# One step in TensorE's loop: a recurrent kernel with one state buffer and a branch on each side of the propagation

## The chip, the core and the metric

The kernel runs on one core of one Trainium2 chip. The metric is the device time of one execution in microseconds. A core has five engines with an instruction stream each: TensorE (PE; its weight loads stand in the profile as PEld), VectorE (DVE), ScalarE (ACT), GpSimd (POOL) and SyncE (SP, which issues the transfers). They wait for one another by semaphores. Each engine has a sequencer that also carries out branches, register operations and waits that are instructions of their own; these stand in the trace with a q behind the engine's name and are not counted as busy.

## The reference, cut to what matters

Four layers follow one another, each with a residual. B = 2, T = 2048, D = 512; the condition is the initial state of both recurrences.

```python
x = x + rnn(x, cond)        # next_h = tanh(prev_h @ Wh + x_t @ Wx + b), T steps in a row
x = x + x * softmax(<cond, x> / sqrt(D), over the 2 sequences)
x = x + tanh(x @ W_ih.T + cond @ W_hh.T + b_hh + b_ih)
x = x + gru(x, cond)

def step(h, inp):           # of the gru, T steps in a row
    x_t, prop = inp         # prop: every 4th step, except the last
    comb = concatenate([x_t, h])
    z = sigmoid(comb @ Wz + bz)
    r = sigmoid(comb @ Wr + br)
    h_cand = tanh(concatenate([x_t, r * h]) @ Wh + bh)
    h_new = (1.0 - z) * h + z * h_cand
    h_next = where(prop, tanh(h_new @ Wp + bp), h_new)
    return h_next, h_new
```

## The kernel before, in words

Time is cut into 128 chunks of 16 steps (STEPS), a chunk into 4 groups of 4 steps (PROP). The rnn runs 3 chunks (LAG) ahead of the gru, the layers between lie between them, and in steady state one pass i of every engine does one step of the rnn and one of the gru for each of 16 steps. Only what hangs on the state is in the step; what hangs on the input is made a chunk at a time (the projections), goes through DRAM and comes back as seeds, which ScalarE copies into a PSUM bank ahead of the products that are added to it.

TensorE does in a step, in this order: ps_r (state times the weights of r, 64 matmuls), ps_z (48), ps_c (r times state, 64), ps_l (the rnn's, 48); function step. ps_r and ps_c are made in two halves of the feature tiles (halved_product), and the next engine begins on the low half. For ps_z the state is needed as three bf16 parts: VectorE subtracts the top halves twice (split_state, lines 800 and 804). Each product is transposed by VectorE (z_T at line 827; ps_r and ps_c at 741; l_T of the rnn), ScalarE makes the tanh, and VectorE's scan (line 858) makes the new state: (1 - z) h + z c in one pass, low half first. The scan of the low half raises state_ready[0], on which the next step's ps_r waits. After the fourth step of a group the scan writes h_pre instead, TensorE makes the propagation (ps_p, 32 matmuls), VectorE transposes it, and ScalarE writes its tanh as the new state (line 995). GpSimd adds each new state to the output's input (line 399, y) and raises y_ready.

The state has two buffers: a step with even u enters with h_odd and leaves in h_even, one with odd u the other way round (entering and scanned). A scan may write its buffer when the y of the state that lay there is done; split_state waits for that at line 799, with the count t - 1, right behind the wait for state_ready at line 798 and ahead of the subtraction at line 800. The helper after (line 218) is a wait that is left out where the count is not positive. In ScalarE's seed_gate it stands behind the wait for the fetched gate seeds, which is only there in steps with a new piece.

TensorE runs its steady part as a loop with branches of its own. The body is a pair of steps, since the two steps read different buffers (pair_of_steps); its registers even and odd hold the two step counts, which one fused register instruction raises after the first of the four feature tiles of ps_l in the odd step. Line 671 goes back to the pair until the group's four steps are done. Then come the propagation (673), the branch of line 674 (early or late groups of the chunk), that of 676 or 688, and the projection of the group: logits and the rnn's input after the first group, mid after the second, gates after the third, z after the fourth. Lines 682, 686, 692 and 697 go back to the pair. The group behind which a projection stands has its name below. The whole stands three times (full, fed, drain), as the last chunks lack an input; last_chunk is a smaller loop (tail_pair) for the last chunk, behind which the last four steps stand unrolled. The other engines run a loop over chunks with 16 unrolled steps.

## Time and profile before

| | |
|---|---|
| time, median of 3 runs | 7794.21 us (7791.9 to 7794.97) |
| span of the profiled execution | 7788.3 us |
| instructions in it | 1085382 |
| busy: PE, PEld, DVE, ACT, POOL | 98%, 95%, 74%, 59%, 24% |
| granted clock of TensorE, in tenths | 9 (9 or more, the upper level of 2.4 GHz) in every slice but the first, which has 7 |
| DMA, in tenths of 16 engines | 2 in the first slice, 0 behind it; 105.25 MB in all |

The profiled execution is 5.9 us shorter than the median of the runs. Matmuls are pipelined and their ends are modelled, so a matmul row lasts longer than the distance to the next row of its engine; distances are read from start to start. A step is some 3.14 us long, four of them with a propagation and a projection make a group, 512 groups the gru. Times in the timeline are us from the start of the span.

### The profile page before, as it was taken

The page shows a single profiled execution, that of the slowest core. Times are in us where ns is not written, and L with a number is a line of the kernel's source. Part 1 is how long each engine was busy: PE and PEld are TensorE (multiplying, and loading weights), DVE is VectorE, ACT ScalarE, POOL GpSimd, SP SyncE. Part 2 cuts the span into 40 slices and gives each one's busy share as a digit, 9 for nine tenths or more (in the row PEclk, how much of TensorE's full clock was granted, in tenths as well). Part 3 has the DMA queues.
Part 4 walks back from the last instruction along what each step waited for, and adds up shares of the span by engine and source line. Part 5 has one row for each costly group of instructions (what it writes and reads, how often), then busy time and mean ns, then how long its engine had stood idle before and what let it go on. Part 6 is the DMA issues. An engine that isn't in the chain of part 4 may idle for free.

```text
span 7788.3 us, 1085382 instructions
## 1 busy us (share of the span) xinstructions
PE 7651.5 (98%) x492632; PEld 7376.8 (95%) x492632; DVE 5745.9 (74%) x31679; ACT 4597.4 (59%) x27263; POOL 1837.6 (24%) x8079
## 2 busy tenths in 40 slices
PE   5999999999999999999999999999999999999997
PEld 4999999999999999999999999999999999999997
DVE  3777777777777777777777777777777777777776
ACT  2666666666666566666666666666666666666654
POOL 2222222222222222222222222222222222222220
PEclk7999999999999999999999999999999999999999
DMA  2000000000000000000000000000000000000000
GB/s 73 12 12 12 14 12 11 13 12 12 11 14 12 12 13 13 12 11 14 11 12 12 14 12 11 14 11 12 11 14 12 11 13 12 12 11 14 11 11 7
DMA packets 153809, 105.25 MB, mean 14 GB/s; under 512 B 19072, under 2 KB 152576, under 8 KB 152576
## 3 DMA queue, kind: packets, MB, share of 16 engines
q1 hardware_dynamic: 153728, 104.22, 4.4%
q8 instruction: 45, 0.74, 0.0%
q14 instruction: 36, 0.29, 0.0%
HBM read 62.20 MB, written 41.94 MB: 13 GB/s over the span
## 4 chain that ended last, share of the span: by engine, by line
PE 98%; DVE 1%; issue 1%; POOL 0%; ACT 0%; DMA 0%; SPq 0%; POOLq 0%; DVEq 0%
PE ps_r L512 24%; PE ps_c L512 23%; PE ps_l L501 19%; PE ps_z L501 18%; PE ps_mid L479 8%; PE ps_p L490 6%; DVE ps_c L741 0%; DVE l_T L737 0%; PE ps_mid L565 0%; POOL l_state L410 0%; POOL l_state L406 0%; ACT l_state L910 0%; DVE l_pre L786 0%; DMA rnn_h<-w_rnn_h 0%; DVE scan_add L850 0%
## 5 line engine op out<-in xcount | busy, mean ns | idle before, releaser
L512 PE MATMUL ps_c<-c_h,rh 128*2 128x64 f32 x131072 | 2219.3, 219 | 10.0 <-issue 10.0
L512 PEld LDWEIGHTS ps_c<-c_h,rh 128*2 128x2 f32 x131072 | 1888.5, 84 | 11.6 <-issue 11.6
L501 PE MATMUL ps_l<-rnn_h_parts,l_state 128*6 128x128 bf16 x98304 | 1829.9, 220 | 65.7 <-POOL l_state L410 65.2
L966 ACT ACTIVATE r_tanh<-ps_r 128x4 f32<-128x4 f32 x4096 | 710.9, 174 | 1628.2 <-DVE ps_r L741 1552.3
L501 PEld LDWEIGHTS ps_l<-rnn_h_parts,l_state 128*6 128x6 bf16 x98304 | 1536.7, 86 | 101.6 <-ACT ps_l L877 69.9
L741 DVE STREAM_TRANSPOSE ps_r<-ps_r 128x64 f32<-128x64 f32 x4096 | 1087.7, 266 | 403.4 <-PE ps_r L512 303.0
L741 DVE STREAM_TRANSPOSE ps_c<-ps_c 128x64 f32<-128x64 f32 x4096 | 1075.0, 262 | 110.2 <-PE ps_c L512 12.5
L512 PE MATMUL ps_r<-r_h,h_odd 128*2 128x64 f32 x65536 | 1136.8, 219 | 16.5 <-DVE h_odd L858 6.0
L512 PE MATMUL ps_r<-r_h,h_even 128*2 128x64 f32 x65536 | 1103.4, 219 | 14.6 <-DVE h_even L858 11.7
L406 POOL TENSOR_TENSOR l_state<-l_state 128x8 f32<-128x8 f32 x2048 | 415.5, 203 | 2877.2 <-ACT l_state L910 2877.2
L512 PEld LDWEIGHTS ps_r<-r_h,h_odd 128*2 128x2 f32 x65536 | 969.2, 85 | 85.6 <-DVE h_odd L858 33.9
L512 PEld LDWEIGHTS ps_r<-r_h,h_even 128*2 128x2 f32 x65536 | 911.9, 85 | 35.8 <-DVE h_even L858 16.2
L501 PE MATMUL ps_z<-z_h_parts,h_odd 128*6 128x128 bf16 x49152 | 884.9, 219 | 0.0
L501 PE MATMUL ps_z<-z_h_parts,h_even 128*6 128x128 bf16 x49152 | 875.5, 219 | 4.9 <-issue 2.7
L984 ACT ACTIVATE scan_add<-ps_c 128x4 f32<-128x4 f32 x4096 | 689.1, 168 | 321.0 <-DVE ps_c L741 110.9
L501 PEld LDWEIGHTS ps_z<-z_h_parts,h_odd 128*6 128x6 bf16 x49152 | 748.5, 86 | 0.2 <-DVE h_odd L804 0.2
L501 PEld LDWEIGHTS ps_z<-z_h_parts,h_even 128*6 128x6 bf16 x49152 | 738.7, 86 | 5.7 <-issue 3.3
L737 DVE STREAM_TRANSPOSE l_T<-ps_l 128x128 f32<-128x128 f32 x2048 | 649.1, 317 | 102.6 <-PE ps_l L501 100.3
L877 ACT ACTIVATE ps_z<-gates_seeds 128x128 f32<-128x128 f32 x2048 | 576.1, 281 | 160.4 <-DVE z_T L737 21.4
L737 DVE STREAM_TRANSPOSE z_T<-ps_z 128x128 f32<-128x128 f32 x2048 | 649.4, 317 | 4.1 <-PE ps_z L501 4.0
L995 ACT ACTIVATE h_odd<-p_T 128x4 f32<-128x4 f32 x1022 | 155.0, 200 | 751.0 <-DVE p_T L737 751.0
L877 ACT ACTIVATE ps_l<-rnn_seeds 128x128 f32<-128x128 f32 x2048 | 557.7, 272 | 4.5 <-PE ps_mid L529 4.5
(110 smaller groups left out, 10311.0 us busy)
## 6 DMA issues: line engine op xcount, KB each, us to landing
gates_spill<-gates_rows SPq DMA_DIRECT2D x128, 192.0 KB, 2.0
gates_seeds<-gates_spill SPq DMA_DIRECT2D x768, 16.0 KB
x_next<-xT SPq DMA_DIRECT2D x128, 64.0 KB, 1.8
x_mid<-xT SPq DMA_DIRECT2D x128, 64.0 KB, 1.8
rnn_spill<-rnn_rows SPq DMA_DIRECT2D x128, 64.0 KB, 1.6
rnn_seeds<-rnn_spill SPq DMA_DIRECT2D x512, 16.0 KB
gates_seeds<-gates_spill SPq DMA_DIRECT2D x512, 8.0 KB
gates_seeds<-gates_spill SPq DMA_DIRECT2D x256, 32.0 KB
```

The source lines that it names most:

```text
L406: tt(l_state[:, :, 1, :], l_state[:, :, 0, :], top_halves(l_state[:, :, 0, :]), ALU.subtract).then_inc(l_rest_done, 1)
L479: last = nc.tensor.matmul(psum[QUAD * j:QUAD * j + rows, 0:width], stationary(k), weights(k, j), start=(k == 0 and not seeded), stop=(k == ...
L490: last = nc.tensor.matmul(psum[QUAD * j:QUAD * j + B, 0:P], stationary(k), w[:, k, P * j:P * (j + 1)], start=False, stop=(k == KT - 1), sk ...
L501: last = nc.tensor.matmul(psum[QUAD * j:QUAD * j + PARTS * B, 0:P], state_parts(k), w_parts[:, k, j, q, :], start=False, stop=(k == KT - 1 ...
L512: last = nc.tensor.matmul(pair[QUAD * j:QUAD * j + B, n, at:at + W], stationary(k), w[:, k, P * j + W * n:P * j + W * (n + 1)], start=Fals ...
L737: return nc.vector.transpose(tile, psum[:, 0:P])
L741: nc.vector.transpose(pieces[n].rearrange("p k r -> p (k r)"), pair[:, n, at:at + W]).then_inc(T_done[n], 1)
L877: return nc.scalar.activation(psum[:, 0:P], rows, ACT.Copy)
L966: nc.scalar.activation(r_tanh[:, k, :], r_T[n][:, :, 0:B], ACT.Tanh, scale=0.5).then_inc(r_tanh_done[n], 1)
L984: nc.scalar.activation(scan_add[:, k, :, 0], c_T[n][:, :, 0:B], ACT.Tanh).then_inc((c_and_kept_done, c_tanh_high_done)[n], 1)
L995: nc.scalar.activation(part(h_odd, 0, k), p_T[:, k, 0:B], ACT.Tanh).then_inc(state_ready[n], 1)
```

## The change

TensorE's loop body is one step. There is one state buffer h beside h_pre: every step enters with h and, but for the fourth of a group, leaves in h. One register now counts the steps, raised by 1 in each. The branch between early and late groups is taken ahead of the propagation instead of behind it; the propagation stands in both arms, each followed by the second branch. The tail is a loop to the end: the branch behind the group's four steps decides whether a propagation follows, and the last four steps are no longer unrolled.

As the scan at the end of step t now writes over the state of step t - 1, which GpSimd reads for y, VectorE has to wait for that y within step t: the wait for y_ready leaves split_state and stands, with the count t, ahead of the wait for z_product and the transposition z_T.

```diff
@@ -135,7 +135,7 @@
...
         scan_add = sb("scan_add", KT, B, SCAN)
-        h_even, h_odd, h_pre = (sb(n, KT * B * SCAN + PARTS - 1) for n in ("h_even", "h_odd", "h_pre"))
+        h, h_pre = (sb(n, KT * B * SCAN + PARTS - 1) for n in ("h", "h_pre"))
@@ -245,13 +245,7 @@
...
                 return h_pre, h_pre_ready, group(i, u)
-            return h_odd if u % 2 else h_even, state_ready, t + AHEAD + 1
-
-        def entering(u):
-
-
-
-            return h_even if u % 2 else h_odd
+            return h, state_ready, t + AHEAD + 1
@@ -393,10 +387,10 @@
...
                 t = STEPS * (i - LAG) + u
-                h, ready, count = scanned(i, t, u)
+                made, ready, count = scanned(i, t, u)
                 pool.wait_ge(ready[1], count)
                 rows = slice(B * u, B * (u + 1))
-                tt(y[:, :, rows], x3[:, :, rows], part(h, 0), ALU.add).then_inc(y_ready, 1)
+                tt(y[:, :, rows], x3[:, :, rows], part(made, 0), ALU.add).then_inc(y_ready, 1)
@@ -581,11 +575,10 @@
...
-            def step(rnn, gru, t, u, advance=None):
+            def step(rnn, gru, t, advance=None):
...
                 if gru:
-                    h = entering(u)
                     halved_product(ps_r, R_AT, lambda k: part(h, 0, k), r_h, state_ready, t, r_product)
@@ -613,7 +606,7 @@
...
                 for u in range(STEPS):
-                    step(True, False, STEPS * i + u, u)
+                    step(True, False, STEPS * i + u)
                     if i > 0 and u == 3:
@@ -632,20 +625,15 @@
...
             pe.wait_ge(z_weight_parts, SPLIT_OPS)
-            names = ("even", "odd", "stop", "groups", "chunk", "after_logits", "after_mid", "after_gates", "x_due", "seeds_due")
-            even, odd, stop, groups, chunk, after_logits, after_mid, after_gates, x_due, seeds_due = (pe.alloc_register(n) for n in names)
-            turns = {even: AHEAD, odd: AHEAD + 1, stop: AHEAD + PROP, groups: 1, chunk: LAG, after_logits: AHEAD + PROP + 1,
+            names = ("now", "stop", "groups", "chunk", "after_logits", "after_mid", "after_gates", "x_due", "seeds_due")
+            now, stop, groups, chunk, after_logits, after_mid, after_gates, x_due, seeds_due = (pe.alloc_register(n) for n in names)
+            turns = {now: AHEAD, stop: AHEAD + PROP, groups: 1, chunk: LAG, after_logits: AHEAD + PROP + 1,
                      after_mid: AHEAD + 2 * PROP + 1, after_gates: AHEAD + 3 * PROP + 1, x_due: 16 * (LAG + 2), seeds_due: LAG + 1}
...
-            def two_steps_on():
-                pe.reg_add(even, even, 2)
-                pe.reg_add(odd, odd, 2)
-
-            def pair_of_steps(rnn):
-                step(rnn, True, even, 0)
-                step(rnn, True, odd, 1, two_steps_on)
+            def one_step_on():
+                pe.reg_add(now, now, 1)
@@ -665,51 +653,52 @@
...
                 pe.addr_align(256, offset=0, max_nops=0)
-                pe.br(label("pair"))
-                with arm("pair"):
-                    pair_of_steps(rnn)
-                    pe.br_lt(even, stop, on_true=label("pair"), on_false=label("group"))
+                pe.br(label("step"))
+                with arm("step"):
+                    step(rnn, True, now, one_step_on)
+                    pe.br_lt(now, stop, on_true=label("step"), on_false=label("group"))
                 with arm("group"):
+                    pe.br_lt(now, after_mid, on_true=label("early"), on_false=label("late"))
+                with arm("early"):
                     propagation(groups)
-                    pe.br_lt(even, after_mid, on_true=label("early"), on_false=label("late"))
-                with arm("early"):
-                    pe.br_lt(even, after_logits, on_true=label("logits"), on_false=label("mid"))
+                    pe.br_lt(now, after_logits, on_true=label("logits"), on_false=label("mid"))
                 with arm("logits"):
...
                     next_group()
-                    pe.br(label("pair"))
+                    pe.br(label("step"))
                 with arm("mid"):
...
                     next_group()
-                    pe.br(label("pair"))
+                    pe.br(label("step"))
                 with arm("late"):
-                    pe.br_lt(even, after_gates, on_true=label("gates"), on_false=label("last"))
+                    propagation(groups)
+                    pe.br_lt(now, after_gates, on_true=label("gates"), on_false=label("last"))
                 with arm("gates"):
...
                     next_group()
-                    pe.br(label("pair"))
+                    pe.br(label("step"))
                 with arm("last"):
...
                     next_chunk()
-                    pe.br_lt(chunk, last, on_true=label("pair"), on_false=label("done"))
+                    pe.br_lt(chunk, last, on_true=label("step"), on_false=label("done"))
                 nc.switch_bb(label("done"))
...
-                pe.br("tail_pair")
-                with nc.body("tail_pair", valid_engines=[pe.engine]):
-                    pair_of_steps(False)
-                    pe.br_lt(even, stop, on_true="tail_pair", on_false="tail_group")
+                pe.br("tail_step")
+                with nc.body("tail_step", valid_engines=[pe.engine]):
+                    step(False, True, now, one_step_on)
+                    pe.br_lt(now, stop, on_true="tail_step", on_false="tail_group")
                 with nc.body("tail_group", valid_engines=[pe.engine]):
+                    pe.br_lt(now, STEPS * (CHUNKS + LAG), on_true="tail_propagation", on_false="tail_end")
+                with nc.body("tail_propagation", valid_engines=[pe.engine]):
                     propagation(groups)
                     next_group()
-                    pe.br_lt(even, STEPS * (CHUNKS + LAG) - PROP, on_true="tail_pair", on_false="tail_end")
+                    pe.br("tail_step")
                 nc.switch_bb("tail_end")
-                for n in range(2):
-                    pair_of_steps(False)
@@ -728,9 +717,7 @@
...
                 nc.vector.memset(rh[:, k[0]:k[1], :], 0.0).then_inc(rh_ready[n], AHEAD - 1)
-            for h in (h_even, h_odd):
-                last = nc.vector.memset(part(h, 2), 0.0)
-            last.then_inc(h_parts_ready, AHEAD - 1)
+            nc.vector.memset(part(h, 2), 0.0).then_inc(h_parts_ready, AHEAD - 1)
             dve.wait_ge(banks_clear, 4)
@@ -753,7 +740,7 @@
...
             for n, k in enumerate(PIECES):
-                nc.vector.tensor_copy(part(h_odd, 0, k), cond[:, k, :]).then_inc(state_ready[n], AHEAD)
+                nc.vector.tensor_copy(part(h, 0, k), cond[:, k, :]).then_inc(state_ready[n], AHEAD)
@@ -794,9 +781,7 @@
...
                 t = STEPS * (i - LAG) + u
-                h = entering(u)
                 dve.wait_ge(state_ready[1], t + AHEAD)
-                after(dve, y_ready, t - 1)
                 tt(part(h, 1), part(h, 0), part_top(h, 0), ALU.subtract).then_inc(h_rest_done, 1)
@@ -821,8 +806,9 @@
...
                             dve.wait_ge(r_tanh_done[n], t + 1)
-                            nc.vector.scalar_tensor_tensor(rh[:, k, :], r_tanh[:, k, :], 1.0, part(entering(u), 0, k), ALU.add, ALU.mult).then_inc(rh_ready[n], 1)
-
+                            nc.vector.scalar_tensor_tensor(rh[:, k, :], r_tanh[:, k, :], 1.0, part(h, 0, k), ALU.add, ALU.mult).then_inc(rh_ready[n], 1)
+
+                        after(dve, y_ready, t)
                         dve.wait_ge(z_product, t + 1)
@@ -847,15 +833,15 @@
...
                         dve.wait_ge(z_tanh_done, t + 1)
-                        nc.vector.scalar_tensor_tensor(scan_add[:, :, :, 1], z_tanh[:, :, :], 1.0, part(entering(u), 0), ALU.add, ALU.mult).then_inc(c_and_kept_done, 1)
+                        nc.vector.scalar_tensor_tensor(scan_add[:, :, :, 1], z_tanh[:, :, :], 1.0, part(h, 0), ALU.add, ALU.mult).then_inc(c_and_kept_done, 1)
                         transpose_piece(1, c_product, ps_c, C_AT, c_T, c_T_done, t + 1)
-                        h, ready, _ = scanned(i, t, u)
+                        made, ready, _ = scanned(i, t, u)
                         for n, k in enumerate(PIECES):
...
                                 dve.wait_ge(c_tanh_high_done, t + 1)
-                            nc.vector.tensor_tensor_scan(scan_row(h, k),
+                            nc.vector.tensor_tensor_scan(scan_row(made, k),
                                                          scan_mul[:, k, :, :].rearrange("p k b s -> p (k b s)"),
@@ -992,7 +978,7 @@
...
                                     act.wait_ge(p_T_done, group(i, u))
-                                nc.scalar.activation(part(h_odd, 0, k), p_T[:, k, 0:B], ACT.Tanh).then_inc(state_ready[n], 1)
+                                nc.scalar.activation(part(h, 0, k), p_T[:, k, 0:B], ACT.Tanh).then_inc(state_ready[n], 1)
                             seed(ps_p, bias_p[:, :]).then_inc(p_seeded, 1)
```

## Rows read from the trace of the kernel before

**Rows 1.** The page: busy time and the chain that ended last.
```profile
PE 7651.5 (98%) x492632; PEld 7376.8 (95%) x492632; DVE 5745.9 (74%) x31679; ACT 4597.4 (59%) x27263; POOL 1837.6 (24%) x8079
...
PE 98%; DVE 1%; issue 1%; POOL 0%; ACT 0%; DMA 0%; SPq 0%; POOLq 0%; DVEq 0%
```

**Rows 2.** Timeline, steps 2 to 3 of a group: start us, length us, engine, line, operation.
```profile
4023.18 0.86 PE L501 MATMUL ps_l<-rnn_h_parts,l_state 128*6 128x128 bf16 x48
...
4023.86 1.08 PE L512 MATMUL ps_r<-r_h,h_odd 128*2 128x64 f32 x64
...
4024.21 0.21 POOL L399 TENSOR_TENSOR y<-x,h_odd 128x8 f32<-128x8 f32 x1 [1.32 <-DVE h_odd L858]
...
4025.65 0.32 DVE L737 STREAM_TRANSPOSE z_T<-ps_z 128x128 f32<-128x128 f32 x1
...
4026.00 0.28 ACT L877 ACTIVATE ps_z<-gates_seeds 128x128 f32<-128x128 f32 x1
...
4026.32 0.85 PE L501 MATMUL ps_l<-rnn_h_parts,l_state 128*6 128x128 bf16 x48
...
4026.57 0.47 ACT L984 ACTIVATE scan_add<-ps_c 128x4 f32<-128x4 f32 x2
4026.76 0.50 DVE L858 TENSOR_TENSOR_SCAN h_even<-scan_mul,scan_add 128x12 f32<-128x12 f32 x2
...
4027.00 0.46 PE L512 MATMUL ps_r<-r_h,h_even 128*2 128x64 f32 x20
```

**Rows 3.** Timeline, step 4 of the same group and the propagation behind it.
```profile
4028.79 0.32 DVE L737 STREAM_TRANSPOSE z_T<-ps_z 128x128 f32<-128x128 f32 x1
...
4029.20 0.28 ACT L877 ACTIVATE ps_z<-gates_seeds 128x128 f32<-128x128 f32 x1
...
4029.75 0.44 ACT L984 ACTIVATE scan_add<-ps_c 128x4 f32<-128x4 f32 x2
4029.94 0.47 DVE L858 TENSOR_TENSOR_SCAN h_pre<-scan_mul,scan_add 128x12 f32<-128x12 f32 x2
...
4030.18 1.06 PE L490 MATMUL ps_p<-prop_w,h_pre 128*2 128x128 f32 x32
...
4031.06 0.65 PE L479 MATMUL ps_mid<-rcz_x,x_new 128*32 128x128 f32 x16
```

**Rows 4.** Line 218: whole span, then 4028.6 to 4029.6 (ns min/median/max, first and last start).
```profile
L218 DVEq EVENT_SEMAPHORE  x1932: 21/21/21, 121.7 to 7781.7; - x194
L218 ACTq EVENT_SEMAPHORE  x1419: 17/17/17, 35.5 to 7752.3; - x178
...
L218 ACTq EVENT_SEMAPHORE  x1: 17/17/17, 4029.1 to 4029.1; - x1
```

**Rows 5.** Branches of TensorE's sequencer, lines 671 and 674: ns min/median/max, start.
```profile
L674 PEldq COMPARE_BRANCH  x1: 68/68/68, 4000.7 to 4000.7; - x1
...
L671 PEldq COMPARE_BRANCH  x1: 69/69/69, 4014.8 to 4014.8; - x1
...
L674 PEldq COMPARE_BRANCH  x1: 208/208/208, 4015.3 to 4015.3; - x1
...
L671 PEldq COMPARE_BRANCH  x1: 203/203/203, 4023.6 to 4023.6; - x1
```

**Rows 6.** Timeline, TensorE: propagation and projection of the gates group.
```profile
4014.89 1.05 PE L490 MATMUL ps_p<-prop_w,h_pre 128*2 128x128 f32 x32
4015.84 1.94 PE L479 MATMUL ps_mid<-rcz_x,x_new 128*32 128x256 f32 x32
```

**Rows 7.** DMA queues from 268 to 7478 us: packets, MB, share.
```profile
q1 hardware_dynamic: 141624, 87.45, 4.0%
```

**Rows 8.** Timeline, TensorE: entry of a loop copy, then the last four steps.
```profile
7545.52 0.63 PE L512 MATMUL ps_r<-r_h,h_even 128*2 128x64 f32 x32 [1.49 <-issue]
...
7770.37 0.72 PE L512 MATMUL ps_c<-c_h,rh 128*2 128x64 f32 x35 [1.33 <-issue]
...
7780.90 0.28 PE L512 MATMUL ps_c<-c_h,rh 128*2 128x64 f32 x3 [1.74 <-issue]
```

## Prediction

> **What bounds the kernel now.** The page first: TensorE is called busy for 98% of the span and carries 98% of the chain that ended last [rows 1]. That alone would make any added TensorE instruction a loss and any wait on another engine harmless. One step in the timeline says something narrower. In the third step of a group the products follow one another without a gap until ps_l, which starts at 4026.32; the next step's ps_r starts at 4027.00 [rows 2], 0.68 us on, and that start belongs to another engine. VectorE's scan of the state starts at 4026.76 (the row merges its two halves) and TensorE 0.24 us after it; in the next step the scan starts at 4029.94 and TensorE's propagation again 0.24 us after it, at 4030.18, later behind its own work than before [rows 2, 3]. TensorE's start follows the scan. Behind it the reader can follow the chain back on VectorE and ScalarE: scan at 4026.76, tanh of c at 4026.57, copy of the seed for ps_z at 4026.00, transposition z_T at 4025.65 to 4025.97 [rows 2]. So two chains of nearly the same length run beside each other: the TensorE stream, and the way of the state through z_T. A delay in z_T has no cover.
>
> That this is so the next step shows. There ScalarE's copy into ps_z comes 0.09 us behind the end of z_T (4029.11 to 4029.20) where it came 0.03 us behind it in the step before (4025.97 to 4026.00) [rows 2, 3]. What differs is one wait instruction that ScalarE carries there [rows 4]: that seed waits for the fetch of the gate seeds and for z_T, two semaphores. Of the 0.06 us, 0.04 are still there at the scan (1.15 us behind the start of z_T, against 1.11) and at TensorE's next start (1.39 against 1.35) [rows 2, 3].
>
> **The change part by part.** *The wait that moves on VectorE.* The wait for y_ready leaves split_state and goes in front of z_T, with a count one higher. As a wait it costs nothing: GpSimd's sum is done at 4024.42, z_T starts at 4025.65, 1.2 us later [rows 2]. But z_T now waits for two semaphores, y_ready first and z_product second. Where two waits stand before one instruction of this program, the second becomes an instruction of its own: the rows of line 218 (the helper after, which is the second wait both in split_state and in the seeds with a fetch) are EVENT_SEMAPHORE instructions on VectorE and ScalarE [rows 4]. In split_state this second wait was y_ready, long fulfilled, and the first, which is on time, stayed with the operation. In front of z_T the second is z_product, the one that is late. So the wait instruction ends when TensorE's product is done and z_T comes behind it, as the copy of ps_z came behind its wait in the step of rows 3. The price there is 0.06 us; the wait instruction itself takes 21 ns on VectorE against 17 on ScalarE [rows 4], so I scale by 21/17 and take **0.074 us**. Bounds: 0.04, what reached the scan in rows 3, and 0.12, twice ScalarE's price. Nothing is queued behind z_T that could go ahead of it: z_pre, the transposition of c and the scans stand behind it on VectorE, and ScalarE's tanh of z and TensorE's next ps_r wait for them. In split_state nothing is gained, since the subtraction there waits for the scan itself.
>
> The Trainium skill (Advanced Engine Details and Errata, Sequencer Loop) says that other engine instructions can be read and queued while a control instruction runs; by that z_T would stand ready when its wait ends and the price would be near nothing, and the sum that of the first rival below. The later ps_z copy of rows 3 speaks against it.
>
> *Steps.* Three of four steps in a group hand over to the next step's ps_r: 12 in a chunk, 12 x 0.074 = 0.89 us. The fourth hands over to the propagation and is counted with the branches.
>
> *More returns.* The loop now branches back three times in a group where it did once. Cost: none. At the return that exists, the branch starts at 4023.6, 0.4 us after ps_l, and takes 203 ns [rows 5]; ps_l to the next ps_r is 0.68 us (4023.18 to 4023.86), the same as the 0.68 from 4026.32 to 4027.00, where no branch stands [rows 2]. TensorE's work already issued hides it; with the cover gone each would cost up to 0.20 us. One addition per step instead of a fused pair of additions per two steps stands at the same place under the same cover.
>
> *The branch that moves ahead of the propagation.* The comparison that tells early from late groups stood behind the propagation (line 674) and now stands ahead of it; for the late groups (gates, z) it is taken and lasts 208 ns, for the early ones 68 [rows 5]; between two sequencer instructions lie some 0.06 us. In the gates group the branch of line 671 starts at 4014.8, lasts 69 ns, and the propagation starts at 4014.89 [rows 5, 6]: nothing else holds it, so 0.27 us are added. Back come 0.08: the projection followed the propagation by 0.95 us (4014.89 to 4015.84) where 32 such products need 0.88 (4030.18 to 4031.06) [rows 3, 6]. Net 0.19 in this instance; where the branch of 671 is less late, less: I take 0.15. In the z group ps_l starts 0.66 us behind z_T as in rows 2 (4025.65 to 4026.32), so at 4029.45, line 671 is reached 0.42 us later (4023.18 to 4023.6) and ends at 4029.94; with 0.06 + 0.21 + 0.06 the propagation starts at 4030.27 instead of 4030.18: 0.09, and nothing comes back. The early groups pay 0.07 us of the wait and up to 0.13 of the comparison ahead of the propagation and save up to 0.13 behind it: between -0.13 and +0.2, I take -0.03 for both together. Sum of the four: 0.15 + 0.09 - 0.03 = 0.21 us a chunk.
>
> The Trainium skill (Advanced Engine Details and Errata, Control Flow Timing) gives some 108 ns for a comparing branch and 51 for an unconditional one. Here the taken one lasts 208, the one not taken 68 [rows 5]; by the page's figure the late groups would lose about 0.2 us a chunk less, and the total would be some 25 us lower. The trace has the durations, so they are used.
>
> *Code that is fetched.* In steady state nothing is fetched: between 268 and 7478 us the DMA queues hold no packet of kind instruction [rows 7]. TensorE stalls on code only where it enters a loop copy: in the second step of the one at 7539 twice 1.49 us (one of the two rows stands) [rows 8]. That second step is gone from all four loop copies; bounds 0 and 4 x 2.98 us, I take half, 6 us. The last four steps stood unrolled behind the loops and stalled too (1.33 and 1.74 us are the largest of five such waits, some 5.3 together [rows 8]); they now run in the loop that is there. Against it stand three second copies of the propagation. Gain about 11 us, between 0 and 18.
>
> *Sum.* 128 chunks x (0.89 + 0.21) = 141 us, less 11: **+130 us** on a span of 7788.3, so 7918. The median of the runs stands 5.9 us above that span; predicted time **7924 us** (+1.7%).
>
> **The rivals.** *The wait is free, and the time stays (not slower).* If y_ready gets the instruction of its own and z_product stays with z_T, or if z_T starts as soon as its wait ends, VectorE's chain is as before. It decides below about 0.01 us a step, the little by which TensorE is not the bound. For it: the y sum is 1.2 us early. Against it: line 218 is the second wait on both engines [rows 4]. Then only the branches remain, 128 x (0.15 + 0.09 - 0.13) = 14 us, less 11: 7797 us.
>
> *The change frees TensorE (faster).* As before, and the late comparison is covered as the returns are, while the early groups keep their 0.13 us: -17 us, code -18: 7759 us. Against it: line 671 ends as the propagation starts [rows 5, 6].
>
> *The returns show.* If the issue ahead of TensorE isn't rebuilt in a loop of one step, the two new returns of a group cost 0.20 us each, of which VectorE's delay hides 0.07: 512 x 2 x 0.13 = 133 us more, 8057 us. Against it: the existing return is covered after one step that followed on another without a branch, and the issue had run some 0.26 us ahead by its end (4023.6 to 4023.86) [rows 2, 5].
>
> **How the numbers follow.** Forecast 0.83, wait free 0.10, faster 0.04, returns show 0.03. The forecast's own range: with 0.04 us, 128 x (0.48 + 0.15) - 18 = 63 us; with 0.12, 128 x (1.44 + 0.25) = 216 us; 7857 to 8010. I trim both ends a little, 7860 to 7990, which leaves out the three rivals and a few hundredths of the forecast, 2 in 10 in all. A measurement of this kernel can tell about 0.2%, 16 us. Faster 0.04, same 0.10 (the free wait at 7797 lies within 7779 to 7810), slower 0.86 (forecast and returns).
>
> **What would show it.** In the changed kernel VectorE should hold some 2047 wait instructions on the line of z_product and none on line 218 for y_ready; z_T should start about 0.07 us later behind the start of ps_r (1.79 us there now, 4023.86 to 4025.65), and the whole step should take 3.21 us instead of 3.14 (4023.86 to 4027.00), with idle time of TensorE ahead of ps_r that ends by VectorE's scan [rows 2]. The propagation of the gates group should start some 0.27 us later behind its ps_l, the projection of the mid group sooner behind its propagation, and the fetch of code should end sooner at the last steps. If z_T stands at its old place, the first rival holds; if z_T is late but the step as long as before, the chain through z_T was not the bound; if ps_r is late without a late scan, it is the branch.

## The result and the profile after

| | before | after |
|---|---|---|
| time, median | 7793.88 us (7791.9 to 7794.97) | 7914.8 us (7912.05 to 7917.76) |
| ratio to before, 95% interval | 1 | 1.0152 (1.0140 to 1.0164) |
| span of the profiled execution | 7788.3 us | 7910.8 us |
| forecast | | 7924 us (7860 to 7990) |

The change costs 121 us, 1.5%; the forecast was 130 us.

The page of after, the parts that answer to [rows 1]: busy time (us, share of the span, instructions), DMA packets (packets, MB, share) of the instruction queue q8, the chain that ended last, and one group of part 5 (busy us, mean ns, then the idle time ahead of it and what ended most of it). Behind it stand the two groups of before that answer to the last line.

```profile
PE 7759.5 (98%) x492632; PEld 7356.6 (93%) x492632; DVE 5797.4 (73%) x31678; ACT 4589.0 (58%) x27263; POOL 1824.2 (23%) x8079
...
q8 instruction: 35, 0.57, 0.0%
...
PE 97%; DVE 1%; issue 1%; ACT 0%; POOL 0%; DMA 0%; SPq 0%; POOLq 0%; ACTq 0%; DVEq 0%
...
L506 PEld LDWEIGHTS ps_r<-r_h,h 128*2 128x2 f32 x131072 | 1856.3, 85 | 240.7 <-DVE h L844 73.8
```

```profile
L512 PEld LDWEIGHTS ps_r<-r_h,h_odd 128*2 128x2 f32 x65536 | 969.2, 85 | 85.6 <-DVE h_odd L858 33.9
L512 PEld LDWEIGHTS ps_r<-r_h,h_even 128*2 128x2 f32 x65536 | 911.9, 85 | 35.8 <-DVE h_even L858 16.2
```

By its share TensorE is as busy as before (98%), and the chain names VectorE no more than it did. In us its busy time even grew by 108, with the same 492632 products, so most of the added waiting stands in the page as work of TensorE: the modelled end of a matmul row reaches over the gap behind it (in the timeline below ps_l ends at 4094.00, behind the start of ps_r at 4093.90). What shows the wait is the last line: ahead of the weight loads of ps_r TensorE's loader now idles 240.7 us; the two groups of before, one for each buffer, held 85.6 and 35.8. That is 119 us more, and its largest releaser is the scan on VectorE. The granted clock of TensorE reads as before, 9 in every slice but the first, so none of it is clock. Queue q8 holds 35 packets of code where before had 45 (0.74 MB).

The timeline of the group that answers to [rows 2, 3], steps 3 and 4 and the propagation behind them (start us, length us, engine, line, operation):

```profile
4090.69 1.08 PE L506 MATMUL ps_r<-r_h,h 128*2 128x64 f32 x64
...
4092.55 0.32 DVE L724 STREAM_TRANSPOSE z_T<-ps_z 128x128 f32<-128x128 f32 x1
...
4092.90 0.28 ACT L863 ACTIVATE ps_z<-gates_seeds 128x128 f32<-128x128 f32 x1
...
4093.15 0.85 PE L495 MATMUL ps_l<-rnn_h_parts,l_state 128*6 128x128 bf16 x48
...
4093.47 0.44 ACT L970 ACTIVATE scan_add<-ps_c 128x4 f32<-128x4 f32 x2
4093.66 0.47 DVE L844 TENSOR_TENSOR_SCAN h<-scan_mul,scan_add 128x12 f32<-128x12 f32 x2
...
4093.90 0.89 PEld L506 LDWEIGHTS ps_r<-r_h,h 128*2 128x2 f32 x64
4093.90 1.08 PE L506 MATMUL ps_r<-r_h,h 128*2 128x64 f32 x64
...
4095.76 0.32 DVE L724 STREAM_TRANSPOSE z_T<-ps_z 128x128 f32<-128x128 f32 x1
...
4097.18 1.06 PE L484 MATMUL ps_p<-prop_w,h_pre 128*2 128x128 f32 x32
```

The step from 4090.69 to 4093.90 takes 3.21 us where it took 3.14 [rows 2]. z_T starts 1.86 us behind ps_r, not 1.79, and everything behind it on VectorE and ScalarE keeps its distance: the scan 1.11 us behind z_T, TensorE 0.24 us behind the scan, as in [rows 2]. ps_l still starts 2.46 us behind ps_r, so TensorE's own work did not move; the gap from ps_l to the next ps_r grew from 0.68 to 0.75 us. This is the shape that the prediction asked for.

The wait instruction of after on the line of z_product, over the whole span, and what is left of VectorE on the line of the helper after (ns min/median/max, first and last start):

```profile
L812 DVEq EVENT_SEMAPHORE  x2047: 21/21/21, 173.7 to 7906.9; - x187
```
```profile
L218 DVEq EVENT_SEMAPHORE  x8: 21/21/21, 121.1 to 143.3; - x8
```

One late wait instruction in each step, 2047 of them, and the early ones of [rows 4] are gone.

**Where the 121 us lie.** From the starts of ps_r in both traces, between 300 and 7480 us, the mean length of each of a chunk's 16 steps can be taken (about 120 chunks for each). A group has the name of the projection behind it, as so far; its fourth step includes the propagation and that projection. The steps that follow on a projection are named by it. Differences to before, in ns; the last column is a remainder, the change of the profiled span less 128 times the chunk's sum:

| kernel | 1st to 3rd step, typical | 3rd step after the logits projection | the four 4th steps: z, mid, gates, logits group | chunk | span, us | outside the chunks, us |
|---|---|---|---|---|---|---|
| after | +67 | +143 | +63, -73, +187, +50 | +1069 | +122.5 | -14 |
| e1_waits_swapped | +1 | +80 | +61, -32, +194, +101 | +383 | +35.4 | -14 |
| e2_wait_moved_alone | +73 | +75 | +79, +13, +10, -4 | +972 | +121.2 | -3 |
| e3_propagation_once | +1 | +76 | -2, +23, +12, +8 | +139 | +1.6 | -16 |
| e4_branch_ahead_alone | -1 | 0 | +55, -117, +152, +84 | +111 | +11.4 | -3 |
| e9_one_buffer_alone | -1 | +73 | 0, +24, -1, -3 | +82 | +8.3 | -2 |

"Typical" is the mean of nine steps: it leaves out the first steps after the gates and the logits projection, some 0.03 us longer than the others in before already (+43 and +52 in after, +73 in e2, -15 to -27 in e1 and e4, +7 in e3), and the third after logits, which has a column. The fourth steps of the mid, gates and logits groups scatter from chunk to chunk where the branch is ahead: eight in ten of the logits group's last 5.13 to 5.19 us in before and 5.06 to 5.32 in after. Each row is one execution, and that of e1 is the longest of its six runs (7825.46 us, 10 us above the median), so its chunk is some 0.08 us above a median run's. Four causes can be read off this table: the late wait (typical steps), one extra in a single step, the branches (fourth steps), and code that isn't fetched (last column). The experiments take them one at a time.

### The profile page after: what moved, and what is told of

Read it like the earlier page. It is cut to its first block, busy times and chain, and to the rows that moved or that the text cites. A ratio compares the mean times of both kernels' runs of the same rounds, so it can differ in the third digit from the quotient of the medians.

```text
span 7910.8 us, 1087440 instructions
## 1 busy us (share of the span) xinstructions
PE 7759.5 (98%) x492632; PEld 7356.6 (93%) x492632; DVE 5797.4 (73%) x31678; ACT 4589.0 (58%) x27263; POOL 1824.2 (23%) x8079
## 4 chain that ended last, share of the span: by engine, by line
PE 97%; DVE 1%; issue 1%; ACT 0%; POOL 0%; DMA 0%; SPq 0%; POOLq 0%; ACTq 0%; DVEq 0%
PE ps_r L506 25%; PE ps_c L506 23%; PE ps_l L495 18%; PE ps_z L495 17%; PE ps_mid L473 7%; PE ps_p L484 7%; DVE z_T L724 0%; DVE ps_r L728 0%; DVE l_T L724 0%; ACT ps_z L863 0%; DVE ps_c L728 0%; POOL l_state L404 0%; POOL l_state L400 0%; ACT l_state L896 0%; ACT r_tanh L952 0%
## 5 line engine op out<-in xcount | busy, mean ns | idle before, releaser
L506 PE MATMUL ps_r<-r_h,h 128*2 128x64 f32 x131072 | 2233.9, 219 | 33.3 <-DVE h L844 20.2
L506 PEld LDWEIGHTS ps_r<-r_h,h 128*2 128x2 f32 x131072 | 1856.3, 85 | 240.7 <-DVE h L844 73.8
L495 PE MATMUL ps_z<-z_h_parts,h 128*6 128x128 bf16 x98304 | 1753.1, 219 | 0.9 <-DVE h L789 0.8
L495 PEld LDWEIGHTS ps_z<-z_h_parts,h 128*6 128x6 bf16 x98304 | 1474.0, 86 | 10.6 <-DVE h L789 1.4
L728 DVE STREAM_TRANSPOSE ps_c<-ps_c 128x64 f32<-128x64 f32 x4096 | 1057.3, 258 | 5.4 <-PE ps_c L506 5.4
L809 DVE SCALAR_TENSOR_TENSOR rh<-r_tanh,h 128x4 f32<-128x4 f32 x4096 | 666.6, 163 | 347.4 <-ACT r_tanh L952 347.2
L844 DVE TENSOR_TENSOR_SCAN h<-scan_mul,scan_add 128x12 f32<-128x12 f32 x3072 | 604.7, 197 | 147.3 <-ACT scan_add L970 0.5
L393 POOL TENSOR_TENSOR y<-x,h 128x8 f32<-128x8 f32 x1536 | 319.8, 208 | 1647.4 <-DVE h L844 1632.5
L981 ACT ACTIVATE h<-p_T 128x4 f32<-128x4 f32 x1022 | 155.0, 200 | 811.4 <-DVE p_T L724 811.4
L484 PE MATMUL ps_p<-prop_w,h_pre 128*2 128x128 f32 x16352 | 544.1, 272 | 27.9 <-issue 18.0
```

The costliest lines, as they stand in the source:

```text
L484: last = nc.tensor.matmul(psum[QUAD * j:QUAD * j + B, 0:P], stationary(k), w[:, k, P * j:P * (j + 1)], start=False, stop=(k == KT - 1), sk ...
L495: last = nc.tensor.matmul(psum[QUAD * j:QUAD * j + PARTS * B, 0:P], state_parts(k), w_parts[:, k, j, q, :], start=False, stop=(k == KT - 1 ...
L506: last = nc.tensor.matmul(pair[QUAD * j:QUAD * j + B, n, at:at + W], stationary(k), w[:, k, P * j + W * n:P * j + W * (n + 1)], start=Fals ...
L728: nc.vector.transpose(pieces[n].rearrange("p k r -> p (k r)"), pair[:, n, at:at + W]).then_inc(T_done[n], 1)
L809: nc.vector.scalar_tensor_tensor(rh[:, k, :], r_tanh[:, k, :], 1.0, part(h, 0, k), ALU.add, ALU.mult).then_inc(rh_ready[n], 1)
L844: nc.vector.tensor_tensor_scan(scan_row(made, k), scan_mul[:, k, :, :].rearrange("p k b s -> p (k b s)"), scan_add[:, k, :, :].rearrange(" ...
```

## The experiments

**The two waits turned round.** After, with z_product first and y_ready second.

```diff
-                        after(dve, y_ready, t)
                         dve.wait_ge(z_product, t + 1)
+                        after(dve, y_ready, t)
```

> The changed kernel with one edit: ahead of z_T the wait for z_product stands first and the one for y_ready second. Theory (of two waits the second becomes an instruction of its own, and z_T comes late because that second one is the late one): the instruction of its own is now y_ready, fulfilled 1.2 us before, z_T goes back by about 0.07 us in each step, a step from 3.20 to 3.14 us; 128 chunks x some 0.95 us = 122 us less than the changed kernel, 7793 us. Rival A (the branches and the propagation that stands twice cost the time): unchanged, 7915 us. Rival B (any second wait at this place costs the same, or y_ready itself is late): unchanged, 7915 us.

Measured: 7815.26 us, ratio 1.0033 (1.0020 to 1.0045). Against before in runs beside it (7790.97 us) 24 of the 121 us are left; some 97 are gone by the order of two lines. The timeline of e1, the third step of the z group, and the wait instructions on the line of the helper after:

```profile
4048.27 1.08 PE L506 MATMUL ps_r<-r_h,h 128*2 128x64 f32 x64
...
4050.06 0.32 DVE L724 STREAM_TRANSPOSE z_T<-ps_z 128x128 f32<-128x128 f32 x1
...
4051.41 1.08 PE L506 MATMUL ps_r<-r_h,h 128*2 128x64 f32 x64
```
```profile
L218 DVEq EVENT_SEMAPHORE  x2055: 21/21/21, 122.2 to 7819.7; - x187
```

z_T is back at 1.79 us and the step at 3.14. The 2047 wait instructions are all still there (beside 8 of the prologue), now on the line of the helper, for y_ready. They run some 0.1 us ahead of z_T and cost nothing. So the wait instruction is not what costs; being the late one is. The expected 7793 us were missed by 22, which is 0.17 us a chunk: the branches stay, and the expectation left less for them than they take (the table's fourth steps hold 0.32 us a chunk in the profiled run), and one step in a chunk is 0.08 longer.

**The wait moved alone.** Before, with both buffers and both loops as they were; only y_ready goes from split_state to the place ahead of z_product.

```diff
                 dve.wait_ge(state_ready[1], t + AHEAD)
-                after(dve, y_ready, t - 1)
...
+                        after(dve, y_ready, t - 1)
                         dve.wait_ge(z_product, t + 1)
```

> The kernel before with one edit: the wait for y_ready (count t - 1 as before, two buffers as before) leaves split_state and stands ahead of the wait for z_product, as in the change. Theory: each step 0.07 us longer, 12 x 0.07 us a chunk and some 0.15 us more where the fourth step hands over to the propagation, 128 x 1.0 = 128 us: 7922 us, more than the changed kernel, which fetches less code. Rival A (branches): 7794 us. Rival B (y_ready late because the count is one higher with one buffer): 7794 us, as the count is the old one.

Measured: 7907.51 us, ratio 1.0150 (1.0134 to 1.0165). One line moved costs 117 us against before beside it, nearly what the whole change does, and 14 less than expected (7922); the late wait has 0.10 us a chunk in the four fourth steps, where 0.15 was expected. The rows of e2:

```profile
4085.40 1.08 PE L512 MATMUL ps_r<-r_h,h_odd 128*2 128x64 f32 x64
...
4087.26 0.32 DVE L737 STREAM_TRANSPOSE z_T<-ps_z 128x128 f32<-128x128 f32 x1
...
4088.61 1.08 PE L512 MATMUL ps_r<-r_h,h_even 128*2 128x64 f32 x64
```
```profile
L826 DVEq EVENT_SEMAPHORE  x2046: 21/21/21, 179.9 to 7904.3; - x186
```

z_T at 1.86, step 3.21. That e2 and after nearly agree is partly chance: e2 lacks the branches' cost, the extra step and the gain in code.

**The propagation once again.** e1, with the propagation ahead of the branch and in one copy.

```diff
                 with arm("group"):
+                    propagation(groups)
                     pe.br_lt(now, after_mid, on_true=label("early"), on_false=label("late"))
                 with arm("early"):
-                    propagation(groups)
...
                 with arm("late"):
-                    propagation(groups)
```

> The changed kernel with the waits ahead of z_T swapped as in the run before and with the propagation once again, ahead of the branch between early and late groups. What is left of the change is the loop of one step, the single buffer, and the tail as a loop. Theory: returns cost nothing (ps_l to the next ps_r stays 0.68 us at all three), only the code that isn't fetched is gained, some 20 us by the changed kernel's own sum: 7774 us. Rival A in its form that the returns of the one-step loop cost: over 7794 us, by up to 0.2 us x 1024.

Measured: 7793.68 us, ratio 1.0005 (0.9996 to 1.0014). It has the loop of one step and two more returns a group than before, and its typical steps differ from before's by -1 to +3 ns, where an uncovered return would add up to 200: the returns are covered. The expected 7774 us were missed by 20 all the same. The smaller code gives its part (-16 outside the chunks), but a chunk is 0.139 us longer, 18 us in all: 0.076 of it is the single step after logits and 0.041 the fourth steps, neither of which the expectation had. Against e1 the branch ahead of the propagation, with its second copy, costs some 22 us.

**The branch ahead alone.** Before, with the early/late branch ahead and the propagation in both arms.

```diff
                 with arm("group"):
-                    propagation(groups)
                     pe.br_lt(even, after_mid, on_true=label("early"), on_false=label("late"))
                 with arm("early"):
+                    propagation(groups)
                     pe.br_lt(even, after_logits, on_true=label("logits"), on_false=label("mid"))
...
                 with arm("late"):
+                    propagation(groups)
                     pe.br_lt(even, after_gates, on_true=label("gates"), on_false=label("last"))
```

> The kernel before with one edit: the branch between early and late groups ahead of the propagation, which stands twice. Theory: by the boundaries measured in the changed kernel less what the late state adds there, z +0.09, gates +0.19, logits +0.03, mid -0.12 us a chunk: 128 x 0.18 = 23 us more, 7817 us. Rival C (what stands ahead of the propagation is hidden by the wait for the state, and what leaves its other side is won): 128 x -0.2 = 26 us less, 7768 us. Rival A (it is the main cost): 7900 us or more.

Measured: 7802.5 us, ratio 1.0015 (1.0006 to 1.0024), less than expected. The fourth steps add up as expected (0.174 us a chunk against 0.18), but the first steps after the gates and logits projections are 27 and 24 ns shorter than before and give some of it back. The late groups pay (gates +152, z +55); of the early ones mid gives back 117 ns, and logits pays 84: its propagation starts 0.99 us behind ps_l on the mean instead of 0.84, and only 0.06 come back behind it. The timeline of TensorE at the gates projection, in after; it answers to [rows 6], and the branches behind it to [rows 5]:

```profile
4081.68 1.06 PE L484 MATMUL ps_p<-prop_w,h_pre 128*2 128x128 f32 x32 [0.15 <-issue]
4082.56 1.91 PE L473 MATMUL ps_mid<-rcz_x,x_new 128*32 128x256 f32 x32
```
```profile
L659 PEldq COMPARE_BRANCH  x1: 76/76/76, 4081.3 to 4081.3; - x1
```
```profile
L661 PEldq COMPARE_BRANCH  x1: 208/208/208, 4081.4 to 4081.4; - x1
```
```profile
L677 PEldq COMPARE_BRANCH  x1: 70/70/70, 4081.9 to 4081.9; - x1
```

The branch of 661 is taken and lasts 208 ns right ahead of the propagation, and the idle time is put down to issue, to nothing another engine does. The projection follows after 0.88 us, where it took 0.95. At the mid projection of the same chunk the gain behind the propagation shows (propagation to projection 0.89 us in after, the first two rows; 1.05 in before, the last two):

```profile
4066.60 1.08 PE L484 MATMUL ps_p<-prop_w,h_pre 128*2 128x128 f32 x32
4067.49 1.08 PE L473 MATMUL ps_mid<-ih,x 128*32 128x128 f32 x32
```
```profile
4000.13 1.09 PE L490 MATMUL ps_p<-prop_w,h_pre 128*2 128x128 f32 x32
4001.18 1.08 PE L479 MATMUL ps_mid<-ih,x 128*32 128x128 f32 x32
```

**One buffer alone.** In after, e1 and e3, and in neither e2 nor e4, the third step after the logits projection is some 76 ns longer than the typical steps explain. Before with its loop of two steps and its propagation, but with one buffer (and y_ready second, as in e1):

```diff
-        h_even, h_odd, h_pre = (sb(n, KT * B * SCAN + PARTS - 1) for n in ("h_even", "h_odd", "h_pre"))
+        h, h_pre = (sb(n, KT * B * SCAN + PARTS - 1) for n in ("h", "h_pre"))
...
-            return h_even if u % 2 else h_odd
+            return h
...
-                after(dve, y_ready, t - 1)
...
                         dve.wait_ge(z_product, t + 1)
+                        after(dve, y_ready, t)
```

> Edit: the kernel before with its loop of two steps and its propagation as they were, but one state buffer; the wait for y_ready, which one buffer needs ahead of the scan, stands second behind the wait for z_product, where it cost no more than 0.003 us a step. It tells the loop of TensorE from the buffer. If the one buffer as such makes the third step after the logits group longer: l_T there 0.225 us behind the split subtraction, step 3.414 us, 128 x 0.076 = 10 us more than before, and the code of the two-step loop is still fetched: 7802 us; e3_propagation_once with 7794 then gained about 8 us by its smaller code alone. If TensorE's loop of one step makes it longer: 0.099, 3.338 us and 7792 us, and the smaller code gains nothing beyond what that step costs.

Measured: 7798.78 us, ratio 1.0012 (1.0003 to 1.0021). The extra is there (+73 ns in the table): it belongs to the one buffer and not to TensorE's loop. That split_state has lost its wait does not make it either, since e2 lacks that wait too, with two buffers, and has no extra. VectorE's timeline in that step, before and then e9:

```profile
4052.99 0.47 DVE L858 TENSOR_TENSOR_SCAN h_odd<-scan_mul,scan_add 128x12 f32<-128x12 f32 x1
4053.49 0.18 DVE L800 TENSOR_TENSOR h_odd<-h_odd 128x8 f32<-128x8 f32 x1
4053.59 0.32 DVE L737 STREAM_TRANSPOSE l_T<-ps_l 128x128 f32<-128x128 f32 x1
4053.83 0.13 DVE L804 TENSOR_TENSOR h_odd<-h_odd 128x8 f32<-128x8 f32 x1
```
```profile
4057.20 0.47 DVE L856 TENSOR_TENSOR_SCAN h<-scan_mul,scan_add 128x12 f32<-128x12 f32 x1
4057.71 0.17 DVE L797 TENSOR_TENSOR h<-h 128x8 f32<-128x8 f32 x1
4057.93 0.32 DVE L735 STREAM_TRANSPOSE l_T<-ps_l 128x128 f32<-128x128 f32 x1
4058.17 0.13 DVE L801 TENSOR_TENSOR h<-h 128x8 f32<-128x8 f32 x1
```

In e9 l_T starts 0.22 us behind the start of the first subtraction, that is 0.05 behind its end; in before, 0.10 behind its start, while it still ran. The second subtraction is late by as much, and ps_z waits for it. In the 15 other steps of a chunk l_T overlaps the subtraction in both kernels. What sets this step apart is GpSimd's product for x (0.46 us, 4052.96 to 4053.42 in before), which stands beside the high half of the scan ahead; that half takes 0.47 us there in both kernels, where a half of the scan with no product of GpSimd beside it takes at most 0.19 (before). Why the transposition then waits in the one and not in the other the traces don't say.

**Two guesses at that wait**, each one edit on e3: the address of h, and the place of VectorE's code.

```diff
-        h, h_pre = (sb(n, KT * B * SCAN + PARTS - 1) for n in ("h", "h_pre"))
+        h_pad, h, h_pre = (sb(n, KT * B * SCAN + PARTS - 1) for n in ("h_pad", "h", "h_pre"))
```

> Edit: e3_propagation_once with an unused buffer of the same size allocated ahead of h, so that h lies where h_odd lay. It is to explain the third step after the logits group, 0.076 us longer in all kernels with one buffer: VectorE's transposition l_T there starts 0.225 us behind the first split subtraction instead of 0.099. If the place of the state in memory does it: 0.099 again, step 3.338 instead of 3.414 us, 128 x 0.076 = 10 us less, 7784 us. If the one buffer as such does it, or the place of VectorE's code: 0.225 and 7794 us.

```diff
-            nc.vector.memset(part(h, 2), 0.0).then_inc(h_parts_ready, AHEAD - 1)
+            for state in (h_pre, h):
+                last = nc.vector.memset(part(state, 2), 0.0)
+            last.then_inc(h_parts_ready, AHEAD - 1)
```

> Edit: e3_propagation_once with one more memset on VectorE ahead of the loop, as the kernel with two buffers has it; everything in VectorE's program behind it lies one instruction further on. If the place of VectorE's code makes l_T of the third step after the logits group late: it starts 0.099 us behind the split subtraction instead of 0.225 there, and a like delay may show at another instruction; step 3.338 us, time 7784 us or what the new place costs. If the one buffer or its address does it: 0.225, 3.414 us and 7794 us.

Measured: 7795.53 us (1.0006, 0.9997 to 1.0015) and 7794.92 us (1.0003, 0.9994 to 1.0013). In both l_T starts 0.225 us behind the subtraction and the step takes 3.414 us. Neither guess holds; a shift by one instruction and a shift by one buffer are all that was tried of each kind.

**ScalarE's late wait.** The late wait on ScalarE that gave the price [rows 3] stands in both kernels, three times a chunk. Its waits turned round on e3 (e5) and on before alone (e8):

```diff
+                after(act, T_done, STEPS * (i - LAG) + u)
                 for piece, (first, _) in enumerate(GATE_PIECES):
                     if u == first:
                         act.wait_ge(gates_fetched[piece], 16 * 2 * B * (i - LAG + 1))
-                after(act, T_done, STEPS * (i - LAG) + u)
```

> Edit: e3_propagation_once with the two waits of ScalarE's seed copies turned round, so that the wait for the fetch (long fulfilled) is the instruction of its own and the wait for z_T stays with the copy. Theory (a late second wait costs wherever it stands): in the steps that carry it (three in a chunk) z_tanh starts 2.354 us behind ps_r instead of 2.414 and the low half of the scan 0.047 us sooner; where TensorE follows that scan this is 3 x 0.047 x 128 = 18 us, so 7776 us, and less by what TensorE's own branch then holds. Rival (the fetch is the wait that is late, or TensorE is bound by its branch there): no change, 7794 us.

> Edit: the kernel before with only the two waits of ScalarE's seed copies turned round (fetch second, z_T with the copy). Theory: the price of the late second wait at the three steps of a chunk that carry it, 0.047 us at the scan, 3 x 0.047 x 128 = 18 us at most: 7773 us, faster than both kernels. Rival (TensorE's branch holds the propagation there by itself): 7788 to 7791 us, as before.

Measured: e5 7791.1 us, ratio 0.9998 (0.9989 to 1.0007); e8 7787.07 us, ratio 0.9992 (0.9983 to 1.0001). Both intervals hold 1. The timeline of e8, the step that answers to [rows 3]:

```profile
4025.41 0.32 DVE L737 STREAM_TRANSPOSE z_T<-ps_z 128x128 f32<-128x128 f32 x1
...
4025.76 0.28 ACT L877 ACTIVATE ps_z<-gates_seeds 128x128 f32<-128x128 f32 x1
...
4026.52 0.50 DVE L858 TENSOR_TENSOR_SCAN h_pre<-scan_mul,scan_add 128x12 f32<-128x12 f32 x2
...
4026.76 1.06 PE L490 MATMUL ps_p<-prop_w,h_pre 128*2 128x128 f32 x32
4027.67 1.08 PE L479 MATMUL ps_mid<-rcz_x,x_new 128*32 128x128 f32 x32
```

Both expectations of a gain were missed. The delay itself goes as expected: the seed copy comes 0.03 us behind z_T, not 0.09, and the propagation 1.35 us behind the start of z_T, not 1.39. But the projection then follows after 0.91 us where it took 0.88 [rows 3], so TensorE's own side takes most of it back; that its branch does so, as the rival had it, is argued and not shown. In the trace a chunk is 45 ns shorter, 128 x 0.045 = 6 us, which is what the median moved by and too little for its interval to exclude no change. No version was shown to beat the kernel before.

## Why the prediction was right

*The split of the two waits, 0.074 us a step.* Right in mechanism and nearly in size. The z_product wait of after starts 1.792 us behind ps_r and takes 21 ns; z_T starts at 1.859, 46 ns behind its end, and before at 1.788 (medians of the third step of the z group). That is 0.071 at z_T, and 0.063 to 0.069 in the length of ten steps (nine typical ones and the third after logits less its extra); e2, with two buffers, has 0.070 to 0.075. Taken over the 12 first to third steps without the single extra, the sum of the differences is 0.77 us a chunk; the prediction had 0.89. Part of the rest lies in the first steps after the gates and logits projections (+43 and +52), which the prediction counted like the others; the larger part is the price of 0.074 itself. e1 and e2 show the cause from both sides.

The Trainium skill (Advanced Engine Details and Errata, Sequencer Loop) says that other engine instructions can be read and queued while a control instruction runs. In these traces z_T comes 46 ns behind the end of the late wait, and 71 ns later than without it. The rival of a wait that costs nothing at its new place is refuted by e2, which pays 117 us for that wait alone.

*The returns, nothing.* Right: e3's typical steps are within 3 ns of before's, with 1024 more returns (128 x 4 x 2). What the prediction called cover holds in each of them.

*The branch ahead of the propagation, 0.21 us a chunk.* The sum is right, 0.227 in the table (63 - 73 + 187 + 50); its parts are less exact. In the gates group the propagation starts 0.31 us later behind its ps_l (predicted 0.27), 0.12 come back behind it (0.08), and 0.187 are left at the next ps_r (0.15 taken). In the z group it starts 0.10 later, and 0.063 are left (0.09, with nothing coming back). The two early groups give -0.023 together (-0.03), which hides -73 ns in mid and +50 in logits. The prediction also let the early groups pay 0.07 us each for the late wait; in e2, which has the wait alone, they show +13 and -4 ns. Over the four fourth steps e2 has 0.10 and e4, with the branch alone, 0.17; together they are 0.227 in after, less than the sum. That a branch that is late beside a scan that is late is partly covered would explain it, but with one execution of each this is argued and not shown. The rival of the free wait put the branch at 0.11 us with z_T on time; e4 has 0.17 and the profiled run of e1 0.32. Of the 0.15 between these two, 0.02 is the one buffer's (e9, +24 in the mid group), up to 0.08 is that e1's profiled run is longer than its median, and the rest no run tells apart.

*Code that is fetched, 11 us.* Right in size: the column outside the chunks has -14 to -16 for the kernels with the loop of one step and -2 to -3 for those with the pair, so some 12 us. As a remainder it holds more than code (in after 3.6 us of it lie ahead of the first propagation, in e1 0.6). The part that can be told apart is the last four steps: from the start of the last propagation to the end of the span before takes 23.2 us and after 17.1, 6 us less, where the prediction counted 5.3. The reading is the prediction's: the second steps of the loop copies no longer stall, nor the last four steps. What stays is each copy's first step and the first pass through the arms, as in the timeline of TensorE in after, which answers to [rows 8]:

```profile
7668.41 0.85 PE L506 MATMUL ps_c<-c_h,rh 128*2 128x64 f32 x48 [1.54 <-issue]
...
7730.08 1.08 PE L506 MATMUL ps_r<-r_h,h 128*2 128x64 f32 x64 [2.92 <-issue]
...
7795.72 0.44 PE L506 MATMUL ps_c<-c_h,rh 128*2 128x64 f32 x17 [1.59 <-issue]
```

Behind 7795.72 no such wait is left, where before had 1.33 and 1.74 us in its last four steps [rows 8].

*What was missed.* The prediction gave the one buffer no cost beside the wait. It costs 0.076 us in one step of a chunk, 128 x 0.076 = 10 us. This made up for most of the first term's excess: 0.77 + 0.076 + 0.227 is 1.07 us a chunk, 137 us, against the 141 of the prediction; with the remainder of -14 outside the chunks that is the change of the span, 122.5. So that the total came out close (130 forecast, 121 measured by the medians) is in part luck: it hides a first term too large by 15 us (128 x 0.12) and a term of 10 us that was absent.

## What to carry to other kernels

Where an instruction has two waits, look in the trace for which of them became an instruction of its own, and write the code so that it is the one that is fulfilled early: the order of two lines was worth some 97 us here, and neither the shares of busy time nor the chain by engine showed it. Price such a wait by a place in the same trace where it already stands late, and check that the chain behind it is the one that the bound engine follows, by the distance from start to start over several steps. Two delays that end at the same instruction need not add up (0.227 us together here, 0.27 as the sum of each alone), so a rival's time need not be the forecast less one term. A branch's price read off one instance can mislead: here its instances scatter by 0.26 us.

## What was unexpected of the hardware

A wait instruction of 21 ns on VectorE delays the operation behind it by 71 ns when it is the late one, and by nothing that shows when it is early (e1: typical steps +1 ns). On ScalarE 17 ns become 60 at z_tanh (e5, e8: 2.414 us behind ps_r with the late wait, 2.355 without it). With one state buffer a transposition on VectorE that doesn't touch the state starts only behind the end of the subtraction ahead of it, 0.225 instead of 0.099 us behind its start, in the same one of a chunk's sixteen steps; neither one other address of the buffer nor code shifted by one instruction changed it, and its cause stays open.
